# A two-sequence transformer stack on Trainium2: the turns in which each engine takes the instructions of both sequences and of the weights, drawn anew

## What was changed

Only the strings change: no instruction, size, buffer or dependence does. Each character still takes one step of its chain; steps of one chain keep their order among themselves, and steps of different chains on one engine change places.

```diff
 ORDER = {
     "pe": (
-        "110010111001010000011001000110100100101000001001001100001011011001111000111010011001001111001101"
-        "000010101010000000011111110110110001111111001011010001001001001011001100001010101010101001001100"
-        "110110001100011001100011001100111110010110001101101100101100001011001100110011011001111100111111"
-        "00100110110000011011110000110110101111111"
+        "100100100001001010110001011010011010101000000101001110001011000101000111011110010101001111001100"
+        "011000100110000011001011111011010001111111000110110001010100100011001001100011010010011001001100"
+        "101101000110011001100110011001101110011000110110101100101100001010110101100101011001111101011111"
+        "10011000110000011011110001010110011111111"
     ),
     "dve": (
-        "11w011000w10w1w011w0010010ww010w00w1w11010000w1001010w11001101010001000100010ww11111011101100100"
-        "000100010111110100010011001100101001011010101011011010101011100101010010101110111011101000000010"
-        "00111101111011001101101101"
+        "1w1001001w01w0w0001w010w01w1w0001w1w101110000w10011001001w1101100001000010010w111110111111000000"
+        "0010w0010111011100010100011101000011011010110011011010101011100101010101001110111011101000000010"
+        "01011101111101000111001111"
     ),
     "act": (
-        "1w10w010ww1w01110001001001w00011w10w100001110100010100101001110110001110000010w01100001111101011"
-        "011010000101010100111111011100000100010111000101010101011011001010010010001011011011110011110010"
-        "110000101100011111111001101"
+        "1w00w10w1w0w0100w000w10011010011w001010111011100010011001010100111001110001000100100011111101010"
+        "110100000011100101111101111000001000101101001010101010110110010100100010100110110111010111110001"
+        "10000011100011101111010111"
     ),
     "pool": (
-        "w1100101001010000011101010101010w11000100000000111100111111100011011110000001101011111"
+        "w100100001110100001011101010101011000100000000111110101111100011011110000001101011111"
     ),
     "sync": (
-        "10wwwwwwwwww0101w01001010110101"
+        "01wwwwwwwwww01w0101001010110101"
     ),
 }
```

## The computation

```python
# x: 16 x 512 x 256, float32; 16 heads of 16 dims; 4 memories
def attn_a(x):                      # elu features, causal linear attention
    q, k, v = heads(x @ w_q.T), heads(x @ w_k.T), heads(x @ w_v.T)
    sq, sk = elu(q) + 1, elu(k) + 1
    rel = einsum('bhsd,mhd->mbhs', sq, memory_norms)
    out_m = einsum('bhsd,mhde->mbhse', sq, memories) / clip(rel, EPS)[..., None]
    mem_out = einsum('mbhse,mbh->bhse', out_m, softmax(rel.mean(-1), axis=0))
    num = einsum('bhsd,bhsde->bhse', sq, cumsum(k_outer_v)); den = clip(sq . cumsum(sk), EPS)
    g = sigmoid(gate)
    return (g * mem_out + (1 - g) * num / den) @ w_o.T

def ffn(x):                         # weights quantized to -1, 0, 1 by their mean magnitude
    return relu(x @ q(W1).T + b1) @ q(W2).T + b2

def attn_b(x):                      # rope, causal softmax over 512 keys
    return softmax(mask(rope(q) @ rope(k).T / 4)) @ v @ W_O.T

x = x + attn_a(norm(x)); x = x + ffn(norm(x))
x = x + attn_b(norm(x)); x = x + ffn(norm(x))
```

## The kernel as it stood

| | |
|---|---|
| time, median of 3 | 278.74 us (275.46 to 283.92) |
| span of the profiled execution | 275.3 us (core 6, the slowest; cores 271.1 to 275.3) |
| TensorE matmul busy | 233.6 us (85%) |
| VectorE busy | 187.5 us (68%) |
| ScalarE busy | 186.8 us (68%) |
| GpSimd busy | 125.9 us (46%) |
| granted TensorE clock, core 6 | 0.922 |
| chain that ended last, by engine | PE 33%, ACT 24%, DVE 21%, DMA 6%, POOL 6%, issue 6% |

### Its profile

How to read it: one execution, slowest core, us unless ns; L and a number is a source line. 1 busy time by engine, 2 the same in 40 slices (tenths; PEclk the granted TensorE clock), 3 DMA queues, 4 the chain that set the end, 5 groups by cost and what they waited for, 6 DMA issues and landing times.

```text
span 275.3 us, 6737 instructions; the slowest of 8 cores (271.1 to 275.3 us)
## 1 busy us (share of the span) xinstructions
PE 233.6 (85%) x2690; PEld 148.8 (54%) x2690; DVE 187.5 (68%) x422; ACT 186.8 (68%) x348; POOL 125.9 (46%) x142
## 2 busy tenths in 40 slices
PE   0699769978897899898976868997798999899896
PEld 0445657867786567554842534534334455454675
DVE  2877598479878946844869999959756136574622
ACT  1689997896856384498377444638779785489850
POOL 8303937896966576688858700000000002355530
PEclk9998995799999599999999965569999999999999
DMA  6991567760000000000457661000000000000012
GB/s 175 245 317 59 136 189 216 231 216 18 2 2 1 7 0 2 5 1 2 129 138 229 194 188 47 3 1 4 2 3 3 3 3 0 2 0 0 2 57 96
DMA packets 14998, 20.17 MB, mean 73 GB/s; under 512 B 2104, under 2 KB 12664, under 8 KB 14968
## 3 DMA queue, kind: packets, MB, share of 16 engines
q1 hardware_dynamic: 13848, 18.70, 23.2%
q10 hardware_dynamic: 1120, 1.05, 1.1%
HBM read 13.32 MB, written 6.29 MB: 71 GB/s over the span
## 4 chain that ended last, share of the span: by engine, by line
PE 33%; ACT 24%; DVE 21%; DMA 6%; POOL 6%; issue 6%; SPq 1%; ACTq 0%; POOLq 0%; DVEq 0%
DVE mxs L1120 10%; PE bank L1267 7%; PE bank L1377 6%; PE bank L1250 4%; ACT place L732 3%; DMA kst<-wall 3%; ACT place L734 3%; PE bank L1209 2%; ACT place L787 2%; PE bank L1448 2%; PE bank L1226 2%; PE bank L1323 2%; POOL place L607 2%; ACT place L756 2%; ACT place L793 2%
## 5 line engine op out<-in xcount | busy, mean ns | idle before, releaser
L1120 DVE TENSOR_REDUCE mxs<-bank 128x2 f32<-128x512 f32 (+6 forms) x70 | 49.5, 760 | 8.8 <-PE bank L1348 8.5
L842 ACT ACTIVATE place<-bank 128x512 f32<-128x512 f32 (+1 forms) x96 | 43.0, 539 | 15.5 <-PE bank L1364 15.2
L584 POOL TENSOR_TENSOR ve<-mv,epsc 128x2 f32<-128x2 f32 x16 | 3.1, 195 | 81.5 <-DVE mv L971 81.3
L645 POOL TENSOR_TENSOR place<-place 128x1024 f16<-128x1024 f32 x16 | 34.6, 2181 | 9.1 <-ACT place L793 9.0
L607 POOL TENSOR_TENSOR place<-place 128x512 f16<-128x512 f32 x22 | 26.0, 1183 | 21.2 <-ACT place L734 21.1
L1267 PE MATMUL bank<-w2q,place 128*128 128x256 f16 x256 | 29.6, 273 | 1.9 <-DVE place L1008 1.7
L1267 PEld LDWEIGHTS bank<-w2q,place 128*128 128x128 f16 x256 | 24.7, 98 | 6.9 <-DVE place L1008 2.7
L1323 PE MATMUL bank<-eyes,mask_keys 64*128 64x64 bf16 (+2 forms) x256 | 19.9, 237 | 8.6 <-ACT eyes L690 2.1
L732 ACT ACTIVATE place<-bank,b1c 128x512 f32<-128x512 f32 x32 | 22.5, 702 | 6.8 <-PE bank L1250 5.8
L1196 PE MATMUL bank<-ident,place 128*128 128x128 f32 x64 | 12.4, 330 | 12.2 <-DVE place L980 11.9
L734 ACT ACTIVATE place<-bank,b1c 128x512 f16<-128x512 f32 x32 | 22.6, 705 | 0.0
(11 more groups left out here) (158 smaller groups left out, 533.4 us busy)
## 6 DMA issues: line engine op xcount, KB each, us to landing
by_row<-place SPq DMA_DIRECT2D x16, 128.0 KB, 4.2
qst<-by_row SPq DMA_DIRECT2D x4, 512.0 KB, 4.4
kst<-by_row SPq DMA_DIRECT2D x8, 256.0 KB, 5.0
by_dim<-place SPq DMA_DIRECT2D x8, 256.0 KB, 2.4
qst<-by_dim SPq DMA_DIRECT2D x8, 192.0 KB, 3.5
kst<-by_dim SPq DMA_DIRECT2D x8, 192.0 KB, 3.8
x<-x SPq DMA_DIRECT2D x4, 256.0 KB, 4.6
f_stage<-w1t SPq DMA_DIRECT2D x1, 1024.0 KB, 9.5
```

Of the source, the lines that this page charges most:

```text
L645: G.tensor_tensor(Q.alp[:, n % 2, :, :], am[:, n % 2, :, :], Q.ahp[:, n % 2, :, :], ALU.subtract).then_inc(s["al"], 1)
L842: A.activation(Q.pf[2 * (n % PAIR_SLOTS) + r][:, S2_COL[k]:S2_COL[k] + S2_W[k]], bank_of(L2, ("S2", n, k, r))[:, 0:S2_W[k]], ACT.Exp, scal ...
L1120: ins = V.tensor_reduce(maxima[:, n // 2, lo:hi, n % 2, i], scores[:, :, Q_AT[i]:Q_AT[i] + (i + 1) * P], AX, ALU.max)
```

## Timing with the edit

Change in run time: +5.1%.

The changed kernel took 291.22 us (median; 290.31 to 291.85) against 281.02 us of the kernel before in the same measurement (275.46 to 283.92); the ratio is 1.0506, with a 95% interval of 1.042 to 1.0593. Two of the four runs of the kernel before, both over 283 us, were in a slower state of the chip, and the ratio leaves them out. The changed kernel is slower by 5%, about 14 us, where 275.7 us (269.5 to 281.5) had been predicted.

The account below looks back on a forecast made before the run. No single engine was taken to bound the kernel: ScalarE at the start, VectorE in the softmax attention. The sum was 278.7 - 2 (start) + 0.5 (x landing second) - 1.5 (softmax attention and rest), about 275.7 us, range 269.5 to 281.5.

Parts of the forecast that it names:

- Nothing is added or removed: Whole kernel: only how long a step waits behind a step of the other sequence can change; no size given.
- The plan of stages is the same: First 96 and 192 turns: TensorE's shares of the two sequences stay within one step; no time given.
- The start gives 2 to 3 us: Start: earlier weight splits and masks remove TensorE's 2.1 us wait and 1 us more; 2 of 3 us kept.
- Sequence 1's x now lands second: TensorE's first wait, 8.9 us: up to 1 us longer, mostly hidden behind the first weights' load; 0.5 us in the sum.
- Exchanges in the softmax attention: TensorE's waits for the maxima, 3.2 us: exchanges make or save about 2 us; 1.5 us gain with the rest.
- The slower side: Early weight splits before their loads land hold ScalarE 2 to 3 us; about 284 us; slower by over 2%: chance 0.15.
- The other half of the slower way: VectorE's full stretch: some exchanges cost 2 to 3 us as well, part of the way to about 284 us.

## Looking back

### Why the prediction was wrong

The main cause of the measured outcome: with the new turns, VectorE's copies and elementwise operations (TENSOR_SCALAR, TENSOR_TENSOR, SCALAR_TENSOR_TENSOR) that have all inputs in SBUF meet GpSimd's long ones more often, and each then waits for the other. VectorE, with the same instructions, was busy 198.2 us and not 186.4 us (medians of the eight cores). With most of GpSimd's work left out in both orders, from the first attention's third output to the end of the rotary step, the kernels took 272.96 us with the old turns and 275.89 us with the new ones, so the gap of 14 us fell to 3 us. That this is the holds and not the length of GpSimd's own steps is argued from the rows: TensorE's waits for GpSimd grew by only 0.9 us. That a hold costs the kernel time was tried directly: where two operations of two elements a partition took their source from PSUM, with the bank given back two operations later, the kernel took 288.7 us instead of 291.22 us.

**Nothing is added or removed, so only the waits for the other sequence can change. This step failed.** It took an instruction's duration as its own. Here it depends on what GpSimd does at that moment: 0.15 or 2.18 us for a half threshold of the quantization, 1.73 and 2.35 us or 2.68 and 4.11 us for the two operations that quantize a weight, 0.13 or 1.27 us for the norm's shift. The trace before had the sign of it: on core 1, VectorE's row for one half threshold (L943) took 1.14 us for two elements and the next one of the same form (L944) 0.15 us. The sum had no term for this, which is to put it at zero, and it measured 11.8 us of VectorE's busy time. It also could not be read from where the turns stand: with the quantization moved four turns back towards its old place, its two operations took 2.69 and 4.10 us again, and the kernel 291.8 us.

The Trainium skill, page "SBUF — State Buffer", section "Who interferes with whom", says that VectorE and GpSimd share one pair of SBUF ports as an exclusive lock for a whole instruction, and that VectorE contends when it runs in a two-port mode, or when it has two SBUF inputs while GpSimd reads SBUF. The trace agrees with the lock: on core 1 of the changed kernel a held half threshold ended at 57.64 us, with a subtraction of GpSimd that ended at 57.61 us; the threshold that reads PSUM took 0.15 us amid it; and of the 32 products of the first attention's combines, which read a PSUM bank, 25 ran beside a long GpSimd operation and none was stretched. In which mode VectorE ran no row shows.

**The plan of stages is the same, and most exchanges are between neighbours. True and worth little.** On core 1, where before a VectorE operation slipped through a gap of 0.21 us in GpSimd's work, there are four subtractions in a row after, and the operation was held for 2.18 us. With the new turns only behind 90 us, the kernel took 282.82 us, 2.3% or 6 us more than before.

**The start gives 2 to 3 us. Wrong in sign.** ScalarE's weight splits did move from 33.5 to 26.1 us, and TensorE's wait for the masks fell from 2.1 to 1.0 us on the slowest cores. But the masks were written no earlier, at 39.8 to 40.4 us on the eight cores against 37.6 to 40.3 us before, and the first combine of sequence 0 came 1.0 us later, that of sequence 1 3.0 us later. Two kernels that differ in the start alone, the new start against the old one, took 287.03 us and 282.82 us: 1.3% or 3.6 us of loss by ratio.

**Sequence 1's x now lands second, up to 1 us and mostly hidden. The mechanism was right, the size was not.** The loads of x changed places, while VectorE still starts with sequence 1. Its first normalized x came at 12.0 us and not at 8.6 us, 3.3 us later, and TensorE's first wait grew from 8.9 to 12.2 us. The prediction read the wait of 8.9 us but did not size the load behind it: the second pair of loads of x carries as many bytes as the first (each pair is two loads of 256 KB). How the start's 3.6 us divide between this and VectorE's waits for GpSimd in the start, which the trace shows as well (1.38 us for a product that took 0.44 us beside it, 1.04 us for a copy of 0.17 us), was not tried.

**Exchanges in the softmax attention may save or cost 2 us, and this and the rest of the run give 1.5 us of gain. Wrong in sign.** VectorE's maxima take the same time in both, 49.5 and 49.7 us in all, so GpSimd does not hold them. Sequence 0's last maximum comes 3.3 us later again than its 21st, relative to before, and about 1 us of this is gone by the end. In that stretch the granted clock was 0.77 to 0.79 on all cores with the new turns, and with the old ones 0.78 to 0.79 on five cores and 0.96 to 0.97 on three. Core 0, before and after, at nearly the same clock (the last three numbers are the clock, the DMA share and GB/s):

```profile
170.60:194.50 23.90, 19.80 (x274) 9.73 (x276) 20.45 (x33) 16.66 (x39) 0.00 (x0) 0.78 0.01 2
```

```profile
185.60:211.50 25.90, 22.20 (x304) 10.37 (x300) 20.81 (x33) 16.61 (x38) 0.00 (x0) 0.79 0.01 3
```

So about 2 us is the order itself. The rest of the 3.3 us, a difference of medians, comes from the three cores that had the higher clock with the old turns and took 21.7 us. Without most of GpSimd's work the delay is 2.3 us. It is not the main cause, but most of the 3 us that this cut leaves.

**The slower side.** It was named with 284 us and a chance of 0.15, for another reason (ScalarE held by loads that have not landed). ScalarE's waits show nothing of the kind: on no core of the changed kernel did it wait for a load between 10 and 40 us. The range of 269.5 to 281.5 us, built on waits that add up to a few microseconds, missed by 10 us. The other half of the slower way, that exchanges in VectorE's full stretch cost 2 to 3 us, came true with the 2 us of the softmax attention.

### What to carry to other kernels

Before reordering steps between engines, look for one VectorE instruction that appears with several durations, above all a tiny one: lay GpSimd's timeline beside it, which here showed that GpSimd held it. A change of turns can deal these meetings out anew. Compare VectorE's busy time before and after: here the instructions were the same and the busy time was not, and that was the mark of the holds. A small operation on a chain was freed here by giving it a PSUM source, which was worth 2.8 us. Moving a held operation by a few turns brought nothing where GpSimd was busy at the new place too.

### What the runs showed of the hardware

Both engines pay: when the second operation of the quantization (2.35 us alone) met GpSimd's, it took 4.11 us, and GpSimd's two subtractions, 2.13 us each alone, took 6.97 us together.

```profile
69.87 4.23 POOL L645 TENSOR_TENSOR place<-place 128x1024 f16<-128x1024 f32 x2 [0.71 <-ACT place L793]
74.34 6.97 POOL L645 TENSOR_TENSOR place<-place 128x1024 f16<-128x1024 f32 x2 [0.23 <-ACT place L793]
```

These are rows of the changed kernel's GpSimd timeline on core 1, the first pair clear of VectorE's quantization for most of its time (4.23 us), the second beside it. A meeting costs a small VectorE operation as much as a large one: 2.0 us for two elements a partition (0.15 to 2.18 us), 1.8 us for 2048 (2.35 to 4.11 us).

Not every VectorE operation is held. Take those that began while a GpSimd operation of over 0.8 us had at least 0.15 us to run, on all cores of both kernels. None of those with a PSUM input was stretched by more than 0.07 us. Of the copies and elementwise operations with all inputs in SBUF, 199 of 231 took over 0.2 us more than the shortest of their form. But 208 reciprocals and 103 batch-norm statistics, also over SBUF alone, were not stretched by more than 0.03 us. VectorE's reductions over SBUF (the sums of the FFN weights' magnitudes, 128x2048) took 2.23 and 2.27 us on core 1 before and 2.27 us beside GpSimd after, so they were not held.
